# Cross attention outputs computed with the context tiles as stationary operand

## What was changed

The context chunk (125x128) becomes the stationary operand and the 56 columns of turned probabilities are streamed, so the result comes out with the features on the partitions, in two PSUM banks, one for each batch. The transpose that turned the rows before the product with Wv is gone, and ScalarE copies the result once, without scaling, where it scaled and copied, and copied again after the transpose. The division by the sum of probabilities is now made behind the product with Wv: a small matmul with a selection matrix `packed` brings the 112 reciprocals from the 120 rows of the scores to the rows of the result, VectorE copies them out of PSUM, and its addition of the residual becomes a multiply and add. The 12 chunks accumulate in the same order, and the count of value product matmuls stays.

```diff
+        packed = sb("packed", [QP, TP])
...
-        qx = sb("qx", [D, NTOK]); onx = sb("onx", [QP, 2, D])
+        qx = sb("qx", [D, NTOK])
...
+            pool.tensor_copy(packed[:, :].rearrange("p (b n) -> p b n", b=2),
+                             ident[0:QP, :].rearrange("p (b n) -> p b n", b=2)[:, :, 0:NS])
...
-                    act.wait_ge(b_rd, j + 1)
                     act.wait_ge(b_pv, j + 1)
                     if j >= 2:
-                        act.wait_ge(b_ont, j - 1)
-                    nc.scalar.activation(onx[:, j % 2, :], ps[0:QP, 7, 0:D], ACT.Identity,
-                                         scale=stat(j, RDN, 1, QP)).then_inc(b_on, 1)
-                    act.wait_ge(b_ont, j + 1)
-                    if j >= 2:
                         act.wait_ge(b_wv, j - 1)
-                    nc.scalar.copy(oxT[:, j % 2, :].rearrange("p (b n) -> p b n", b=2),
-                                   ps[:, 7, 128:256].rearrange("p (b n) -> p b n", b=2)[:, :, 0:NS]).then_inc(b_one, 1)
+                    nc.scalar.copy(oxT[:, j % 2, :].rearrange("p (b n) -> p b n", b=2), ps[:, 6:8, 128:128 + NS]).then_inc(b_one, 1)
...
                     dve.wait_ge(b_wv, j + 1)
-                    dve.tensor_tensor(y, ps[0:TP, 7, 256:384], res[:, j, :], ALU.add).then_inc(b_y, 1)
+                    dve.tensor_copy(stat(j, RDT), ps[0:TP, 7, 384:385]).then_inc(b_on, 1)
+                    dve.wait_ge(b_on, j + 1)
+                    dve.scalar_tensor_tensor(y, ps[0:TP, 7, 256:384], stat(j, RDT), res[:, j, :], ALU.mult, ALU.add).then_inc(b_y, 1)
...
+                if q == 0 and j >= 2:
+                    pe.wait_ge(b_hte, j - 1)
                 for c in range(4 * q, 4 * q + 4):
                     for b in range(2):
-                        mm = pe.matmul(ps[64 * b:64 * b + NS, 7, 0:D], pxT[0:CR, j % 2, c * QP + 64 * b:c * QP + 64 * b + NS],
-                                       ctxr[0:CR, j % SLOTS, b, c * D:(c + 1) * D],
+                        mm = pe.matmul(ps[:, 6 + b, 128:128 + NS], ctxr[0:CR, j % SLOTS, b, c * D:(c + 1) * D],
+                                       pxT[0:CR, j % 2, c * QP + 64 * b:c * QP + 64 * b + NS],
                                        start=(c == 0), stop=(c == NCC - 1))
...
-                if 0 <= q < NT:
-                    pe.wait_ge(b_on, q + 1)
-                    pe.transpose(ps[:, 7, 128:128 + QP], onx[:, q % 2, :], ident[0:QP, 0:QP]).then_inc(b_ont, 1)
...
+                    pe.wait_ge(b_one, min(r + 2, NT))
...
                     pe.wait_ge(b_one, q + 1)
+                    pe.wait_ge(b_rd, q + 1)
+                    if q >= 1:
+                        pe.wait_ge(b_y, q)
+                    pe.matmul(ps[0:TP, 7, 384:385], packed[:, :], stat(q, RDN, 1, QP), start=True, stop=True)
                     pe.matmul(ps[0:TP, 7, 256:384], oxT[:, q % 2, :], xwvT[:, :], start=True, stop=True).then_inc(b_wv, 1)
```

More of the change, by code:

```diff
@@ L298, in build @@
         b_nb = sem("b_nb"); b_exp = sem("b_exp"); b_ptr = sem("b_ptr"); b_pta = sem("b_pta"); b_pv = sem("b_pv")
-        b_rd = sem("b_rd"); b_on = sem("b_on"); b_ont = sem("b_ont"); b_one = sem("b_one"); b_wv = sem("b_wv"); b_y = sem("b_y")
+        b_rd = sem("b_rd"); b_on = sem("b_on"); b_one = sem("b_one"); b_wv = sem("b_wv"); b_y = sem("b_y")
         b_st = sem("b_st"); b_mv = sem("b_mv"); b_ln = sem("b_ln"); b_rs = sem("b_rs"); b_x2 = sem("b_x2")
@@ L450, in build @@
         ST1, MV1, LN1, LN2, RS1, RS2 = 0, 6, 8, 9, 10, 11
-        MX, M2, NBI, DEN, RDN, HMX, HSM, HRI = 20, 21, 22, 23, 24, 26, 42, 58
+        MX, M2, NBI, DEN, RDN, RDT, HMX, HSM, HRI = 20, 21, 22, 23, 24, 25, 26, 42, 58
         @block.gpsimd
```

## The computation

```python
q = jnp.einsum('bsd,ed->bse', query, Wq) + bq
k = jnp.einsum('bsd,ed->bse', key, Wk) + bk      # key = value = context
v = jnp.einsum('bsd,ed->bse', value, Wv) + bv
scores = jnp.einsum('bqd,bkd->bqk', q, k) * scale
w = jax.nn.softmax(scores, axis=-1)
return jnp.einsum('bqk,bkd->bqd', w, v)
```

## Where the time went without the edit

| | before |
|---|---|
| median of 3 executions | 764.57 us (760.35 to 770.29) |
| the profiled execution, its own time | 762.53 us |
| its span in the trace | 760.8 us |
| PE busy | 631.9 us (83%) |
| PEld (weight loads) busy | 426.2 us (56%) |
| DVE / ACT / POOL busy | 455.9 / 301.3 / 184.2 us |
| granted TensorE clock, mean | 0.896 |
| granted clock, 320 to 440 us (most of the cross attention) | 1.00 |

### One profiled run, no edit

One profiled execution on the slowest core, in us unless ns is written; L12 is line 12 of the kernel. 1 busy time (PEld: TensorE's weight loads), 2 busy tenths in 40 slices (PEclk: granted clock), 3 DMA queues, 4 the chain that ended last, 5 costly groups with the idle time before them and its releaser, 6 DMA issues.

```text
span 760.8 us, 20797 instructions
## 1 busy us (share of the span) xinstructions
PE 631.9 (83%) x8898; PEld 426.2 (56%) x8898; DVE 455.9 (60%) x826; ACT 301.3 (40%) x591; POOL 184.2 (24%) x325
## 2 busy tenths in 40 slices
PE   5849978766776685999999975888779999999995
PEld 2425535533665573555555554666566567676763
DVE  5676987899355664577777624999933232222234
ACT  2651135222343341344444432445533545454531
POOL 8131222423224351022111131223330000000034
PEclk9888987987577696899999995999959999999998
DMA  4000000000002955487877200000000330122101
GB/s 89 0 1 0 2 0 4 4 2 1 4 5 55 216 117 120 100 190 190 189 187 188 72 1 1 3 3 1 1 2 4 124 137 22 56 77 76 63 12 37
DMA packets 27801, 44.82 MB, mean 59 GB/s; under 512 B 12491, under 2 KB 21373, under 8 KB 27715
## 3 DMA queue, kind: packets, MB, share of 16 engines
q1 hardware_dynamic: 27715, 43.56, 22.7%
HBM read 41.66 MB, written 1.89 MB: 57 GB/s over the span
## 4 chain that ended last, share of the span: by engine, by line
PE 56%; DVE 23%; issue 9%; ACT 8%; POOL 2%; SPq 1%; DMA 1%; DVEq 0%; ACTq 0%; POOLq 0%
PE ps L1669 12%; PE ps L1656 10%; PE ps L1577 7%; PE ps L1427 4%; PE ps L1473 4%; DVE small L1158 4%; ACT R L864 3%; PE ps L1509 2%; PE ps L1597 2%; PE ps L1537 2%; DVE R L1239 2%; DVE wb_rep L959 2%; DVE small L1234 1%; DVE R L1010 1%; PE ps L1441 1%
## 5 line engine op out<-in xcount | busy, mean ns | idle before, releaser
L889 ACT ACTIVATE hid<-ps,b1e 128x448 f32<-128x448 f32 x128 | 76.5, 635 | 94.5 <-PE ps L1656 94.5
L1669 PE MATMUL ps<-hid,w2r 128*128 128x448 f32 x256 | 101.9, 540 | 1.6 <-DVE qx L1331 0.9
L1322 DVE TENSOR_TENSOR R<-ps,R 128x448 f32<-128x448 f32 x32 | 20.0, 624 | 107.6 <-PE ps L1669 100.3
L1577 PE MATMUL ps<-R,qtr 32*56 32x384 f32 x1024 | 59.7, 526 | 13.8 <-ACT R L864 8.5
L1669 PEld LDWEIGHTS ps<-hid,w2r 128*128 128x128 f32 x256 | 48.0, 189 | 40.4 <-issue 38.9
L1656 PE MATMUL ps<-xh,w1h 128*128 128x448 f32 x128 | 58.1, 454 | 0.0
L1427 PE MATMUL ps<-R,blockones 128*128 128x512 f32 (+9 forms) x108 | 44.1, 532 | 15.6 <-DVE R L1010 15.6
L1088 DVE STREAM_TRANSPOSE R<-R 128x1536 f32<-128x1536 f32 x32 | 55.0, 1754 | 0.1
L1608 PE MATMUL ps<-R 125*56 125x128 f32 x768 | 48.8, 276 | 0.5 <-DVE stage L1151 0.5
L831 ACT COPY R<-ps 125x480 f32<-125x480 f32 x48 | 26.8, 559 | 56.0 <-PE ps L1597 56.0
L1656 PE MATMUL ps<-xh,w1l 128*128 128x448 f32 x128 | 48.2, 377 | 0.0
(11 more groups left out here) (279 smaller groups left out, 1355.7 us busy)
## 6 DMA issues: line engine op xcount, KB each, us to landing
R<-in_ctx SPq DMA_DIRECT2D x16, 1344.0 KB
R<-ewk SPq DMA_DIRECT2D x8, 896.0 KB, 5.9
qtr<-qkeep SPq DMA_DIRECT2D x64, 56.0 KB, 3.0
R<-in_ctx SPq DMA_DIRECT2D x16, 156.0 KB
w1r<-in_L_ffn_W SPq DMA_DIRECT2D x8, 256.0 KB, 5.9
w2r<-in_L_ffn_W SPq DMA_DIRECT2D x8, 256.0 KB, 2.9
res<-in_x SPq DMA_DIRECT2D x1, 896.0 KB, 6.7
qkeep<-qx SPq DMA_DIRECT2D x8, 112.0 KB, 2.4
```

What stands on the lines that cost most here:

```text
L889: nc.scalar.activation(hid[:, n % 2, f, :], ps[:, 1 + f, 0:CW], ACT.Relu, bias=b1e[:, e % 2, f:f + 1]).then_inc(m_relu, 1)
L1577: pe.matmul(ps[64 * b:64 * b + NS, g, 0:SW], qtr[rs, w, k, b * NS:(b + 1) * NS], cT[rs, w, b, :, k, :], start=(k == 0), stop=(k == 3 and g ...
L1669: mm = pe.matmul(ps[:, out_bank(n), 0:CW], w2r[:, e % 2, f, :], hid[:, n % 2, f, :], start=(f == 0), stop=(f == FC - 1))
```

## On the chip

Slower: a run takes 3.7% more time than it did.

The kernel after took 787.62 us (median of 10 executions, 782.02 to 790.35), the kernel before 764.57 us (median of 10, 752.09 to 770.29): 23 us more. The ratio is 1.0373, with an interval of 1.0315 to 1.0431; it compares with the faster part of the executions of before, which spread over 18 us, and so stands above the 1.030 of the two medians and makes the difference about 28 us. The profiled execution of the kernel after took 779.73 us, its span in the trace was 777.9 us.

A forecast was written before the change was run, and what follows sets the result against it. The prediction took the changed value product to be bound by its loads: 2.1 us more per tile less 0.65 us slack, small terms nearly cancelling, about 1.45 us in 16 steps, 23 us, giving 787 us (764 to 797).

The forecast's parts named there:

- What bounds the loop: Cross attention loop: scores, maximum and exponential form the chain; the value product beside it ends 0.65 us before the next scores.
- Price of a load: Changed value product: each load of 128 columns costs 105 to 107 ns, so 48 take 5.1 us, 2.1 us more per tile.
- Price before: Value product before the change: 48 instructions per tile take about 3.05 us, some 63 ns each.
- The load hides the streaming: Changed value product: bound by its loads, 48 x 107 ns, with nothing added for streaming 56 columns.
- Width: Changed value product: each load of 128 columns fills the array's whole width, so nothing runs beside it.
- The small terms: Scores' stretch: the dropped transpose gives back 0.16 us; the small matmul for the reciprocals costs 0.1 to 0.25 us.
- The sum: Cross attention loop: about 1.45 us more in each of 16 steps, 23 us in all.
- The strongest other way: Value product: loads hide under matmuls at no more than 60 ns, time unchanged at about 763 us; within 2% had chance 0.30.

## Review

### Why the prediction was right

It said 787 us, slower by 3%, from 764 to 797 us; the kernel took 787.62 us against 764.57 us. What made it slower is the value product's weight loads. With the context as stationary operand each of its 48 instructions per tile loads 128 f32 columns over the full width of the array; they follow one another at 110 to 114 ns, 5.44 us per tile in place of about 3.05 us, and the loop of the cross attention grew by 28.4 us. The old product had run beside the softmax with only 0.65 us to spare. With 64 columns loaded instead, and all else the same, the loop was back at 142.8 us (140.1 us before, 168.5 us after) and the kernel at 761.27 us.

- **What bounds the loop.** The prediction put the value product under the softmax, with 0.65 us to spare. That held: it stood nowhere in the chain of waits before, and after the change TensorE waited for nothing between 320 and 440 us and the product stood in the chain.
- **Price of a load.** It set 105 to 107 ns for 128 columns, carried up from loads of 56 and 112. Measured: 110 ns in a row of 32, 114 in a row of 16. The product came to 5.44 us and not 5.1; this is the term that was too small. The Trainium skill, "TensorE: Matmul & The Clock Gate", LDWEIGHTS (loading the stationary operand), puts a load at its columns divided by 1.2 ns, whatever the rows; for 128 columns that is 107 ns, and the trace lies 3 to 7% above.
- **Price before.** It took the old instructions at 63 ns each, a row's whole length divided by its count. From start to start they stood 54 ns apart, so the distance doubled. The sum was hardly touched, since it went by the whole lengths.
- **The load hides the streaming.** The prediction let the streaming of 56 columns cost nothing beside the load. That held. With 120 columns streamed in place of 56 the distance rose only from 110 to 112 ns.
- **Width.** It said that nothing runs beside a load of the full width. With the same 128 columns loaded as two halves into different columns of the array, in turn, two loads took 64 ns together in place of 110 for the one.
- **The small terms.** The dropped transpose was to give 0.16 us and the small matmul to cost 0.1 to 0.25 us. The transpose gave 0.10 us (it and the four behind it took 0.66 us in the chain, the four alone now 0.56), and the small matmul took 0.29 us, both a little worse than said; the product with Wv, not in the sum, took 0.31 us in place of 0.40. Together the stretch of the scores kept its length, 5.21 us after 5.22.
- **The sum.** 1.45 us per step were forecast and 1.76 us measured, 28 us in place of 23. That the total still met 787 us is partly luck: the time outside the loop was shorter in the kernel after, by 11.3 us in the profiled executions. Two places are known. At the start a small copy of VectorE took 0.23 us in place of 11.53 us; with one wait more, which made it 0.23 us in both kernels, they took 760.19 and 785.18 us, 25 us apart (that the wait helps the kernel before stands in its median, 4.8 us less, and not in its ratio of 0.9994, 0.9946 to 1.0043). And behind the loop TensorE no longer waited 2.4 us for a memset of GpSimd, as the longer product of the last tile covers it. The prediction had neither.
- **The strongest other way**, loads of no more than 60 ns that leave the time at 763 us, did not come: that is about the price of 64 columns (61 to 67 ns), not of 128.

The late division, the part of the change that one could suspect first, cost little: alone in the kernel before it took 763.84 us beside 766.74 us, with 3.6 us more in the loop, against 28.4 us of the whole change.

### What to carry to other kernels

Choose the stationary operand by the load, not only by the columns streamed. For f32 each matmul instruction here cost its load, 110 ns for 128 columns and 61 to 67 for 64, and the streaming of 56 or even 120 columns was hidden under a load of 128. Before swapping operands, look whether the old form fills different column groups of the array in turn (columns 0 to 63 and 64 to 127 here), since such loads run side by side, and the swap gives it up. The Trainium skill, "TensorEngine Tiling (Array Packing)", Performance Considerations, advises for at most 64 streamed columns the swap to the other operand together with column tiling; the kernel before is that form, and the runs agree: leaving it cost 28.4 us in the loop. A time that comes out as forecast is no proof of the sum either: here a loop 5 us dearer than forecast met gains elsewhere.

### What the runs showed of the hardware

- Two loads of 64 f32 columns into different column groups take 64 ns together; into the same columns one alone takes 61 to 67 ns.
- A matmul's length in the trace says little of its price: 275 ns at 56 and at 120 streamed columns (medians), at a distance of 110 and 112 ns.
- VectorE's copy of 128x128 f32 took 0.2 us where it ended ahead of GpSimd's fills, and 11.5 or 12.2 us where it met them. The Trainium skill, "SBUF — State Buffer", 🔬 SBUF: two separate sides, has the two engines share a pair of ports that one of them holds for a whole instruction. By that rule the copy waits for the memset of 10.54 us, and the trace agrees, as the copy ended at 20.93 us and the memset at 20.84 us; it had waited through GpSimd's two copies ahead of the memset as well, without a turn in between.
